# Splitting every C product of a Mamba scan between VectorE and GpSimd, with the scan results in SBUF

## The edit

Every unit but the first and the last of each pass (a pass is the units that add into one result) is shared: VectorE multiplies the first 11/16 of the tokens of each state by C, GpSimd the last 5/16, into the same one of three product buffers. The scan result `h` is two buffers in SBUF, used in turn; the PSUM set free gives a fourth decay row and a third projection bank. The copy of the scan's last column into `h_end` becomes an addition of zeros. The buffer of the halved expert weights goes (they are halved in place); three memsets go from GpSimd to VectorE, one load from SyncE's queue to ScalarE's, and steps are reordered in the first, early, tail and last tables.

```diff
-DECAYS, DRIVES, HCS, BANKS = 3, 3, 3, 2
+DECAYS, DRIVES, HCS, BANKS = 4, 3, 3, 3
-ON_POOL, LATE_POOL = (1, 5, 10, 13), (1, 5, 9, 13)
+SHARE = 5 / 16
...
+def ends_pass(g):
+    return (g + 1) % length(g // N) == 0
+def shared(g):
+    return g > 0 and not ends_pass(g)
+def shared_to(g):
+    return sum(shared(i) for i in range(g + 1))
...
-        h_sb, hcp = (sb(n, [128, 2, T]) for n in ("h_sb", "hcp")) if ON_POOL else (None, None)
+        h = sb("h", [128, 2, 2, T])
...
-        h = ps("h", [128, 2, T])
...
             def c_multiply(g):
...
-                nc.gpsimd.tensor_tensor(out=by_state(hcp, states), in0=by_state(h_sb, states), in1=rows(g, 1),
-                                        op=ALU.mult).then_inc(hcp_ok, 1)
+                if g >= HCS:
+                    pool.wait_ge(yacc_ok, g - HCS + 1)
+                size = 2 * T // states
+                at = slice(size - int(size * SHARE), size)
+                nc.gpsimd.tensor_tensor(out=by_state(product(g), states)[:, :, at], in0=by_state(h[:, g % 2], states)[:, :, at],
+                                        in1=rows(g, 1)[:, :, at], op=ALU.mult).then_inc(hcp_ok, 1)
...
-                    if g >= 1 and on_pool(g - 1):
+                    if g >= 1 and shared(g - 1):
                         c_multiply(g - 1)
                     if g + LEAD < UNITS:
                         unit(g + LEAD)
...
+            v.memset(w_dt[:, :], 0.0).then_inc(zero_ok, 1)
+            v.memset(w_xp[:, :, :], 0.0).then_inc(zero_ok, 1)
+            v.memset(small[:, :, :], 0.0).then_inc(zero_ok, 1)
...
-                    hs_out = h_sb if on_pool(g) else hc[:, HCS - 1] if g == 0 else h
+                    hs_out = h[:, g % 2]
+                    if g >= 2:
+                        dve.wait_ge(hc_ok, g - 1)
+                        if shared(g - 2):
+                            dve.wait_ge(hcp_ok, shared_to(g - 2))
...
-                        v.tensor_copy(h_end[:, hf, n0:n0 + states], by_state(hs_out, states)[:, :, T // 2 - 1]).then_inc(end_ok, 1)
+                        v.tensor_tensor(out=h_end[:, hf, n0:n0 + states], in0=by_state(hs_out, states)[:, :, T // 2 - 1],
+                                        in1=zeros[:, 0:states], op=ALU.add).then_inc(end_ok, 1)
...
-                        v.tensor_tensor(out=by_state(product(g), states), in0=by_state(h, states), in1=rows(g, 1),
-                                        op=ALU.mult).then_inc(hc_ok, 1)
+                        v.tensor_tensor(out=by_state(product(g), states)[:, :, at], in0=by_state(hs_out, states)[:, :, at],
+                                        in1=rows(g, 1)[:, :, at], op=ALU.mult).then_inc(hc_ok, 1)
```

More of the change, by code:

```diff
@@ L54 @@
 EARLY = {
-    "PE": {0: [("dt1", 0)], 4: [("cols2", 0)], 5: [("tr1", 2)], 9: [("tr1", 3)], 10: [("z0", 1), ("z1", 1)],
-           11: [("hot", 8)], 12: [("bias", 0)], 14: [("hot", 12)]},
+    "PE": {0: [("dt1", 0)], 4: [("cols2", 0)], 5: [("tr1", 2)], 9: [("tr1", 3)],
+           10: [("hot", 8)], 11: [("hot", 8)], 12: [("bias", 0)], 13: [("z0", 1), ("z1", 1)], 14: [("hot", 12)]},
     "DVE": {0: [("tr1", 1)]},
-    "ACT": {1: [("sp1", 0)], 3: [("u", 1)], 4: [("cols2", 0)], 5: [("tr1", 2), ("diag", 0)], 8: [("xres", 0)], 9: [("tr1", 3), ("xres", 1)], 10: [("z", 1)],
-            13: [("bias", 0)], 14: [("e2h", 0)], 15: [("xres", 2)], 19: [("xres", 3)]},
+    "ACT": {1: [("sp1", 0)], 3: [("u", 1)], 4: [("cols2", 0)], 5: [("tr1", 2), ("diag", 0)], 9: [("tr1", 3)], 11: [("xres", 0)],
+            12: [("bias", 0)], 13: [("e2h", 0)], 14: [("z", 1)], 16: [("xres", 1)], 33: [("xres", 2)], 48: [("xres", 3)]},
     "POOL": {2: [("wdt1", 0)]}, "SP": {},
@@ L83 @@
 TAIL = {
[3 rows of a table removed]
[3 rows of a table added]
     "ACT": {3: [("xn2", 2)], 4: [("tr2", 2)], 5: [("s", 2)], 7: [("g", 2)], 9: [("eu", 2)], 11: [("xn2", 3)],
[5 rows of a table removed]
[4 rows of a table added]
+    "SP": {4: [("store", 1)], 14: [("store", 2)]},
 }
 LAST = {
[1 row of a table removed]
[1 row of a table added]
            ("fo0", 4), ("fo1", 4), ("fo2", 4), ("bt", 4)],
@@ L153, in tokens_of @@
     return slice(128 * chunks(j).start, 128 * chunks(j).stop)
[L156 to L160, removed]
 ENDS = [added(q) for q in range(2 * LATE + 4)]
-TURN = {g: i for i, g in enumerate(a for g in range(UNITS) for a in added_after(g))}
 def order(engine):
@@ L178, in order @@
             if c < LATE - 1 or u < N * LATE:
-                yield from ((s, c) for s in FFN[engine].get(u - N * (c + 1), []))
+                yield from ((s, c) for s in FFN[engine].get(u - N * (c + 1), [])
+                            if c < LATE - 2 or s not in ("bt", "store"))
         yield from TAIL[engine].get(u - N * LATE, [])
@@ L236, in build @@
         w_s1, w_s3, w_s2 = sb("w_s1", [128, HID]), sb("w_s3", [128, HID]), sb("w_s2", [128, HALF, D])
-        w_e1, w_e2h = sb("w_e1", [128, EXPERTS, 128]), sb("w_e2h", [128, EXPERTS, 128])
+        w_e1, w_e2 = sb("w_e1", [128, EXPERTS, 128]), sb("w_e2", [128, EXPERTS, 128])
         bias_rows, misc = sb("bias_rows", [EXPERTS + 1, D]), sb("misc", [128, T])
@@ L260, in build @@
         hc = sb("hc", [128, HCS, 2, T])
-        h_sb, hcp = (sb(n, [128, 2, T]) for n in ("h_sb", "hcp")) if ON_POOL else (None, None)
-        w_e2, yg = sb("w_e2", [128, EXPERTS, 128]), sb("yg", [128, HALF, T])
+        yg = sb("yg", [128, HALF, T])
+        h = sb("h", [128, 2, 2, T])
         taps = yg[:, :, :].rearrange("p h t -> p (h t)").rearrange("p (e k) -> p e k", k=TAPS)
@@ L275, in build @@
         yacc = ps("yacc", [128, T])
-        h = ps("h", [128, 2, T])
         decay = [ps(f"decay{i}", [128, T]) for i in range(DECAYS)]
         bank = [ps(f"bank{i}", [128, T]) for i in range(BANKS)]
-        spare = {"gh": h[:, 0], "eh": decay[0], "fo": decay[2]}
+        spare = {"gh": decay[1], "eh": decay[0], "fo": decay[2]}
         x_in = [sem(f"x_in{b}") for b in range(SEQS)]
@@ L333, in product @@
         def product(g):
-            return hcp if on_pool(g) else hc[:, (multiplied(g) - 1) % HCS]
+            return hc[:, g % HCS]
         def by_state(v, states):
@@ L355, in _ @@
                     sp.dma_start(w_in[:, :], W_in).then_inc(in_w_in, 16)
-                    sp.dma_start(taps.rearrange("p e k -> p (e k)"),
-                                 conv_w.rearrange("e k -> (e k)").partition_broadcast(128)).then_inc(in_w_in, 16)
             for i, vec in enumerate((D_param, sb1, sb3, b1)):
@@ L381, in load_bc @@
                     sp.wait_ge(drive_ok, drives(g))
-                    sp.wait_ge(hcp_ok if on_pool(g) else hc_ok, multiplied(g))
+                    sp.wait_ge(hc_ok, g + 1)
+                    sp.wait_ge(hcp_ok, shared_to(g))
                 for k in range(2):
@@ L422, in _ @@
             pool.dma_start(xp_in[:, :, :], W_xp.rearrange("(h p) r -> p h r", p=128)).then_inc(in_w_mid, 16)
-            link(nc.gpsimd.memset(w_dt[:, :], 0.0))
+            pool.wait_ge(zero_ok, 1)
             pool.dma_start(w_dt[ROW_DT:ROWS, :], W_dt).then_inc(in_w_mid, 16)
@@ L435, in _ @@
             nc.gpsimd.memset(xnT[:, :, 0:TAPS - 1], 0.0).then_inc(pad_ok, 1)
-            nc.gpsimd.memset(w_xp[:, :, :], 0.0).then_inc(zero_ok, 1)
-            nc.gpsimd.memset(small[:, :, :], 0.0).then_inc(zero_ok, 1)
             def unit(g):
@@ L455, in c_multiply @@
                 pool.wait_ge(scan_ok, 2 * (g + 1))
-                if hf == 0 and t0 == 0:
+                if hf == 0 and t0 == 0 or g == PAIRS:
                     for p in range(n0 // 2, (n0 + states) // 2):
                         pool.wait_ge(c_in[p], 16 * (b + 1))
-                if multiplied(g) > 1:
-                    before = max(i for i in range(g) if on_pool(i))
-                    pool.wait_ge(yacc_ok, TURN[before] + 1)
-                nc.gpsimd.tensor_tensor(out=by_state(hcp, states), in0=by_state(h_sb, states), in1=rows(g, 1),
-                                        op=ALU.mult).then_inc(hcp_ok, 1)
+                if g >= HCS:
[4 more added lines that the diff above has]
+                                        in1=rows(g, 1)[:, :, at], op=ALU.mult).then_inc(hcp_ok, 1)
             for item in order("POOL"):
@@ L518, in _ @@
             fn = nc.scalar.activation
+            act.dma_start(taps.rearrange("p e k -> p (e k)"),
+                          conv_w.rearrange("e k -> (e k)").partition_broadcast(128)).then_inc(in_w_in, 16)
             for i, vec in enumerate((ln_g, ln_b, conv_b, b_dt)):
@@ L633, in _ @@
                     act.wait_ge(in_w_ffn, 16 * 10)
-                    fn(w_e2h[:, :, :], w_e2[:, :, :], ACT.Identity, scale=0.5).then_inc(e2h_ok, 1)
+                    fn(w_e2[:, :, :], w_e2[:, :, :], ACT.Identity, scale=0.5).then_inc(e2h_ok, 1)
                 elif s == "a_exp":
@@ L673, in _ @@
                     if b == 0:
-                        act.wait_ge(zero_ok, 2)
+                        act.wait_ge(zero_ok, 3)
```

(50 more changed lines are left out.)

## The program it belongs to

```
x  = x + mamba(layernorm(x))           # x: 4 sequences x 512 tokens x 128, f32
   # mamba: u, z = split(xn @ W_in); u2 = silu(conv4(u)); dt_lo, Bm, Cm = u2 @ W_xp
   # dt = softplus(dt_lo @ W_dt + b_dt)                       256 channels, 16 states
   # h_t = exp(dt_t * A) * h_(t-1) + (dt_t * u_t) * B_t       the scan, per state
   # y_t = sum over states of h_t * C_t;  out = ((y + u2*D) * silu(z)) @ W_out
x  = x + ffn(layernorm(x))             # shared SwiGLU-like expert + 2 of 8 experts by token index
```

## Baseline

| | |
|---|---|
| median of 3 runs | 299.34 us |
| profiled execution: its time / its span | 300.57 us / 298.8 us |
| busy: TensorE | 253.6 us (85%) |
| busy: VectorE | 245.9 us (82%) |
| busy: GpSimd | 223.4 us (75%) |
| busy: ScalarE | 204.7 us (69%) |
| chain that ended last | PE 33%, DVE 32%, ACT 17%, issue 13%, POOL 3% |

### Its profile

How to read it: one execution, slowest core, us unless ns; L and a number is a source line. 1 busy time by engine, 2 the same in 40 slices (tenths; PEclk the granted TensorE clock), 3 DMA queues, 4 the chain that set the end, 5 groups by cost and what they waited for, 6 DMA issues and landing times.

```text
span 298.8 us, 3167 instructions
## 1 busy us (share of the span) xinstructions
PE 253.6 (85%) x900; PEld 145.2 (49%) x900; DVE 245.9 (82%) x329; ACT 204.7 (69%) x340; POOL 223.4 (75%) x139
## 2 busy tenths in 40 slices
PE   2897899977999989777999979779975597896994
PEld 2553344434644533334454534344864266595883
DVE  1866999885999999889697999898799859899321
ACT  1346598999675869998666399979337496947432
POOL 7072999969797989799976897999479868763020
PEclk9999999998999999998899999997999779799999
DMA  6926995076665000766930014785600000001001
GB/s 165 235 72 211 354 387 192 0 247 233 226 222 199 0 10 0 266 210 230 288 133 0 4 40 150 238 317 181 242 1 0 18 17 1 2 1 35 2 0 35
DMA packets 25517, 38.58 MB, mean 129 GB/s; under 512 B 1742, under 2 KB 8707, under 8 KB 25500
## 3 DMA queue, kind: packets, MB, share of 16 engines
q1 hardware_dynamic: 25248, 38.24, 38.3%
q0 software_dynamic: 96, 0.07, 0.2%
q10 hardware_dynamic: 156, 0.07, 0.1%
HBM read 37.06 MB, written 1.31 MB: 128 GB/s over the span
## 4 chain that ended last, share of the span: by engine, by line
PE 33%; DVE 32%; ACT 17%; issue 13%; POOL 3%; DVEq 0%; ACTq 0%; POOLq 0%
DVE h L975 12%; PE yacc L780 12%; PE bank L832 7%; DVE h_sb L975 7%; ACT decay L549 5%; DVE hc L1008 3%; PE bank L912 3%; ACT L538 2%; PE yacc L802 2%; ACT L583 2%; DVE h_sb L980 2%; DVE h L980 2%; POOL drive L449 2%; PE bank L847 1%; PE bank L921 1%
## 5 line engine op out<-in xcount | busy, mean ns | idle before, releaser
L449 POOL TENSOR_TENSOR drive<-wdt,bcbc 128x1024 f32<-128x1024 f32 x63 | 147.4, 2358 | 22.2 <-DVE h L975 11.8
L975 DVE TENSOR_TENSOR_SCAN h<-decay,drive 128x512 f32<-128x512 f32 x82 | 97.0, 1218 | 14.4 <-ACT decay L549 7.7
L780 PE MATMUL yacc<-hc,ident 128*128 128x512 f32 (+1 forms) x240 | 96.1, 534 | 14.0 <-DVE hc L1008 12.0
L549 ACT ACTIVATE decay<-dt,a_neg 128x512 f32<-128x512 f32 x96 | 63.8, 685 | 25.6 <-DVE h_sb L975 17.0
L780 PEld LDWEIGHTS yacc<-hc,ident 128*128 128x128 f32 x240 | 44.9, 195 | 51.6 <-issue 28.8
L1008 DVE TENSOR_TENSOR hc<-h,bcbc 128x1024 f32<-128x1024 f32 x46 | 56.3, 1224 | 1.4
L462 POOL TENSOR_TENSOR hcp<-h_sb,bcbc 128x1024 f32<-128x1024 f32 x16 | 37.7, 2355 | 13.2 <-DVE h_sb L975 10.1
L557 ACT ACTIVATE decay<-dt,a_neg 128x255 f32<-128x255 f32 (+1 forms) x64 | 27.4, 465 | 19.6 <-DVE h L975 6.8
L975 DVE TENSOR_TENSOR_SCAN h_sb<-decay,drive 128x512 f32<-128x512 f32 x28 | 32.9, 1208 | 1.8 <-ACT decay L549 1.8
L780 PE MATMUL yacc<-hcp,ident 128*128 128x512 f32 (+1 forms) x80 | 31.2, 521 | 0.0
L832 PE MATMUL bank<-xnT,w_conv 128*128 128x512 f32 x64 | 28.8, 594 | 1.7 <-ACT xnT L642 1.1
(11 more groups left out here) (136 smaller groups left out, 319.2 us busy)
## 6 DMA issues: line engine op xcount, KB each, us to landing
bcbc<-bc_scratch SPq DMA_DIRECT2D x64, 512.0 KB, 6.3
xin<-in_L_attn_x_dram SPq DMA_DIRECT2D x8, 128.0 KB, 5.1
w_e<-in_L_ffn_w_dram SPq DMA_DIRECT2D x2, 512.0 KB
out_dram<-res SPq DMA_DIRECT2D x6, 128.0 KB, 2.4
yg<-in_L_attn_conv_w_dram SPq DMA_DIRECT2D x1, 512.0 KB, 7.2
w_s<-in_L_ffn_sw_dram SPq DMA_DIRECT2D x3, 128.0 KB
w_in<-in_L_attn_W_in_dram SPq DMA_DIRECT2D x1, 256.0 KB, 3.5
bc_scratch<-small SPq DMA_DIRECT2D x4, 64.0 KB, 1.6
```

What stands on the lines that cost most here:

```text
L449: nc.gpsimd.tensor_tensor(out=by_state(drive[:, g % DRIVES], states), in0=wdt[:, b % 2, hf, t0:t0 + size].unsqueeze(1).broadcast_to([128, ...
L549: fn(decay[r % DECAYS][:, :], dt[:, b % 2, hf, :], ACT.Exp, scale=a_neg[:, hf, n:n + 1]).then_inc(decay_ok, 1)
L780: ins = mm(y, ident[:, :], by_state(product(g), states)[:, i], start=(first and i == 0), stop=(last and i == states - 1))
L975: v.tensor_tensor_scan(hs_out[:, k], decay[r % DECAYS][:, :], drive[:, g % DRIVES, k], 0.0, ALU.mult, ALU.add).then_inc(scan_ok, 1)
```

## Forecast, written ahead of the run

It took VectorE and GpSimd together to bound the kernel while its 64 units run, 30 to 272 us. 299 us less 9 in the units and 3 from start and tail gave 287 us, range 277 to 306.

## Measured

The edit cost 7.2% of the run time.

The changed kernel took 320.92 us (median of four runs, 319.83 to 321.69), the kernel before 298.88 us in the runs beside it: a ratio of 1.072, interval 1.065 to 1.079. It is 22.0 us slower. The profiled execution has a span of 319.2 us, against 298.8 us. The profiled execution of the kernel before was a slow one, 300.57 us, 1.7 us over the median, so a difference of a microsecond or two between the two profiles is not safely the change's.

What follows compares the result with a forecast made beforehand.

Steps and rivals of the forecast that it cites:

- the way that came true: Units' products: VectorE's with two SBUF operands and GpSimd's exclude each other; about 333 us; chance 0.22.
- the change hardly moves the work: Per 16 units, VectorE's products go from 14.7 to 14.8 us, GpSimd's from 9.4 to 10.9 us.
- 55 to 56 of every 60 us: Middle units, after the change: the busy time that VectorE and GpSimd would each need per 16 units.
- a block for a one-source operation only: Reading of the four-element SBUF copy (1.97 us, against 0.16 us from PSUM): it shows no block for two-operand products.
- the rival: Units: products exclude each other, GpSimd's 56 us per stage grow by 14.8 to about 70; 333 us; chance 0.22.
- four stages: The 64 units between 30 and 272 us, taken 16 at a time, some 60 us each.
- the way to the other side: The strongest case for a slower kernel: products exclude each other, some 10 us more per stage, 333 us; chance 0.22.
- 9 us in the units: Four stages: 2 to 2.5 us less in each, as unevenness from whole multiplications, single scan buffer and table loads falls away.
- 3 us from start and tail: Before and behind the units: about 3 us less from the reordered start and tail.

## Review

### Why the prediction was wrong

It forecast 287 us and gave 0.22 to the way that came true.

- **The main cause of the 22.0 us lost.** The change puts the scan results in SBUF, so that VectorE's C product has two SBUF operands; such a product and a GpSimd product that reads SBUF exclude each other, and each waits out the other's. Putting the scan result of the kernel before into SBUF, with no split, took 334.6 us against 299.3. The changed kernel with a tile of ones in place of C as VectorE's factor, and one decay row fewer, took 300.6 us with that tile in PSUM and 322.2 us with it in SBUF. These 21.7 us are nearly all that the change lost.
- **The step that failed: "the change hardly moves the work", so that both engines would need 55 to 56 of every 60 us.** The sums of work were nearly right: where the products do not collide, VectorE's 704 elements took 0.89 us (forecast 0.88) and GpSimd's 320 took 0.87 us (forecast 0.78). What failed is that durations were carried over from a kernel in which VectorE's product read PSUM. In the changed kernel the same products took 1.47 and 1.34 us on average. By 53 products each that is 31 us more on VectorE and 25 us on GpSimd, on the two engines that bound the kernel: both were busy for over 59 of 60 us.
- **The evidence was there, and was discounted.** In the trace before, a copy of four elements out of SBUF took 1.97 us and ended with a GpSimd product, while one out of PSUM took 0.16 us beside another such product. The forecast held that this showed a block for a one-source operation only. The products were blocked too. The Trainium skill, "SBUF — State Buffer", section "Who interferes with whom", states that a VectorE instruction with two SBUF inputs contends with a GpSimd instruction that reads SBUF, and calls the contention an exclusive lock. The traces agree: VectorE's 704-element product took 2.71 us when it started within a drive product, against 0.89 us on average with its factor in PSUM.
- **The size of the rival: 333 us, against 320.9 measured.** The forecast named the exclusion as the way to the other side; its mechanism was right and the price too high. It had the units run from 30 to 272 us, some 60 us for each of four stages, and let a stage grow to about 70 us, "some 10 us" more; four times 10 us on 299 us would moreover give 339 us, not 333. By the first scan and the last product, the units took 250.3 us before, 62.6 us a stage, and 272.1 us in the changed kernel, 68.0 us a stage: 5.4 us more. The lengths without collision add up to 273 us: drive products 148.2, GpSimd's C products 46.1, VectorE's 47.0 and 11.0 (all with the factor in PSUM), and GpSimd's other large products about 20 (in the kernel before). That fits the 272 us if the two engines' products went nearly one after the other.
- **The expected gain: 9 us in the units and 3 us from start and tail.** With the tile of ones in PSUM as VectorE's factor and the change's four decay rows the kernel took 295.3 us, 3.9 us less than before. In its profile the units are 2.7 us shorter and the tail 3.5 us, and the first scan comes 0.5 us later. That is 5.7 us, more than the 3.9 us between the medians, since the profile before is of an execution over its median; which part holds the surplus is not known. The tail was sized well, the units by at least a factor of three too high. VectorE's waits for decay rows fell from 13.7 us to 3.2 us; but those for TensorE's sums at the ends of passes went from 6.9 to 9.1 us, 3.0 us for GpSimd's part came in, and VectorE was busy 3.3 us longer. That kernel has two projection banks where the change has three, and still adds zeros to two SBUF operands in `h_end`, so what the change would gain with neither handicap was not measured.

### What to carry to other kernels

When a buffer moves from PSUM to SBUF, look at each VectorE instruction that reads it: if it now has two SBUF inputs and GpSimd is busy with SBUF operands, add the two engines' products instead of overlapping them. One slow tiny instruction in the trace before, here a copy of four elements at 1.97 us, can warn of what a design will meet; compare its span with what GpSimd does in that moment. The cheapest trial is to move one operand and change nothing else.

### What the runs showed of the hardware

- The blocked time is nowhere in the waits: it lies within the spans of the instructions and counts as busy. VectorE rose from 82% to 89% and GpSimd from 75% to 85%, while with VectorE's factor in PSUM they were busy 248.6 and 228.7 us, 3 and 5 us more than before. VectorE's idle time before its products was 1.8 us, against 1.4 us before. A mean that differs from the same shape elsewhere is the sign to look for.
- Even four elements pay: the addition of zeros took between 0.36 and 2.25 us in the changed kernel, where the copy out of PSUM before took 0.16 us, so replacing the copy by an operation with two SBUF inputs did not avoid the wait.
- One operand in PSUM was enough: beside GpSimd's products, the scans (decay row in PSUM, drive in SBUF) took 1.20 us in the changed kernel and 1.22 us before, and the 704-element products with their factor in PSUM 0.89 us.
- With smaller pieces on GpSimd the products waited less. With whole units on GpSimd, VectorE's 1024-element product in SBUF averaged 1.96 us; with 5/16 of each unit there, the full products averaged 1.80 us and the 11/16 ones 1.47 us. That the pieces' size is the reason was not shown: the two kernels also differ in their buffers and in the order of their steps.
